# Two-layer transformer block with mixtures of experts: the last two expert steps multiplied down in plain fp32 onto rows, and two selection tiles made by ScalarE

## What was changed

The down products of steps 32 and 33 are plain fp32 products, with 128 tokens of `hh` as the stationary operand and the unsplit weights in `rec` as the moving one, so that their sums lie on rows of tokens, two tiles in bank 0 and two in bank 2. The copies and splits of `hh` into high and low parts of these two steps are gone. The sum of the steps before them is copied with the bias and turned, as before, now ahead of step 33's down products, and VectorE adds the turned sums, the residual and the two rows' banks one after the other. Step 33's silu, gating and weighting go in two halves of 256 columns. The router product of step 33 stands ahead of its gate products, and sequence 0's turns stand behind its up products. The second sequence is stored in two pieces of two tiles.

In the gather, the selections of tiles 6 and 7 of the first four experts are made by ScalarE: four squares of (slot minus column number) and then relu(1 minus square). Between them it makes its two copies of the turned slots. TensorE takes all eight tiles and the selections' scores ahead of the two products that spread the slots.

```diff
--- before.py
+++ after.py
...
@@ -47,6 +47,8 @@
 NSTEP = len(STEPS)
 ONSET = {b: min(k for k in range(NSTEP) if STEPS[k][1] == b) for b in range(B)}
 LAST = {b: max(k for k in range(NSTEP) if STEPS[k][1] == b) for b in range(B)}
+PLAIN = 2
+FOLDED = NSTEP - PLAIN
 GW = 3 * P + P
 REC = GW + 2
 EPS = 1e-5
@@ -63,6 +65,7 @@
 RING = 8
 
 RESIDUAL_ROUNDS = (5, 6)
+SQUARED = (6, 7)
 SECOND_PICKS = {0: (0, 2), 1: (2, 5), 2: (5, T)}
 VGROUPS = ((0, 4), (4, HBLK))
 SHIFTS = [28, 24, 20, 16, 12, 8, 4, 0]
@@ -305,6 +308,10 @@
 
         SLOT_BANKS = (5, 1)
         ROW_BANKS = (4, 0)
+
+        def by_token(i):
+
+            return bank[:, 2 * i // TB * 2, i * P:(i + 1) * P]
 
         def second_bank(e):
             return 4 if e < E0 - 1 else 0
@@ -355,10 +362,10 @@
             for n in range(3, PAIRS):
                 sp.wait_ge(Z["split_ready"], n - 2)
                 sp.dma_start(rec[:, n % 3, :], rec_d[n]).then_inc(Z["rec_ready%d" % (n % 3)], 16)
-            for b in range(B):
-                sp.wait_ge(Z["out_ready"], b + 1)
-                sp.dma_start(out_d[:, b * TB:(b + 1) * TB], out[:, b * TB:(b + 1) * TB]).then_inc(Z["stored"], 16)
-            sp.wait_ge(Z["stored"], 16 * B)
+            for n, (t0, t1) in enumerate(((0, TB), (TB, TB + 2), (TB + 2, T))):
+                sp.wait_ge(Z["out_ready"], n + 1)
+                sp.dma_start(out_d[:, t0:t1], out[:, t0:t1]).then_inc(Z["stored"], 16)
+            sp.wait_ge(Z["stored"], 16 * 3)
 
 
         @block.gpsimd
@@ -790,9 +797,9 @@
                 counted = bank[:, (3, 2)[n], 0:T * E0].rearrange("p (t e) -> p t e", t=T)
                 return dve.scalar_tensor_tensor(work[:, n], counted, -NOSLOT, gteq[:, n], ALU.add, ALU.mult)
 
-            numbered(0).then_inc(Z["above_ready"], 1)
+            chain[0] += 1
+            numbered(0).then_inc(Z["dve_chain"], 1)
             link(numbered(1))
-            dve.wait_ge(Z["above_ready"], 1)
             dve.tensor_tensor(slot[:, :, :], work[:, 0], work[:, 1], ALU.add).then_inc(Z["slot_ready"], 1)
             dve.wait_ge(Z["slot_ready"], 1)
 
@@ -820,7 +827,8 @@
                                          ALU.mult, ALU.subtract).then_inc(Z["olo_ready"], 1)
 
             for t in range(T):
-                picks(0, t)
+                if t not in SQUARED:
+                    picks(0, t)
             pick_turned(0, 0)
             pick_turned(0, 1)
             for e in range(E0):
@@ -991,16 +999,43 @@
             gated(7)
             low_hidden(6)
             weighted(7)
-            for k in range(8, NSTEP):
+            def last_gated(h):
+
+                k, cs = NSTEP - 1, slice(h * S // 2, (h + 1) * S // 2)
+                dve.wait_ge(Z["sil_ready"], k + 1 + h)
+                dve.wait_ge(Z["up_psum"], k + 1)
+                dve.scalar_tensor_tensor(gu[:, k % 2, cs], bank[:, 2 + k % 2, cs], bias[:, STEPS[k][0] % SPLITS, 1:2],
+                                         sil[:, k % 2, cs], ALU.add, ALU.mult).then_inc(Z["gu_ready"], 1)
+
+            def last_weighted(h):
+
+                k, cs = NSTEP - 1, slice(h * S // 2, (h + 1) * S // 2)
+                n = sum(u > 0 for u, _ in STEPS)
+                dve.wait_ge(Z["upw_psum"], n)
+                dve.wait_ge(Z["gu_ready"], n + h)
+                dve.tensor_tensor(hh[:, k % 2, cs], gu[:, k % 2, cs], bank[:, 5 - k % 2, cs], ALU.mult)\
+                    .then_inc(Z["hh_ready"], 1)
+
+            def added(n, t0, t1, src, to):
+
+                dve.wait_ge(Z["outT_psum"], n)
+                return dve.tensor_tensor(out[:, t0:t1, :].rearrange("p t d -> p (t d)"), src,
+                                         to[:, t0:t1, :].rearrange("p t d -> p (t d)"), ALU.add)
+
+            for k in range(8, NSTEP - 1):
                 gated(k)
-                low_hidden(k - 1)
+                if k <= FOLDED:
+                    low_hidden(k - 1)
                 weighted(k)
-            low_hidden(NSTEP - 1)
-            for b in range(B):
-                dve.wait_ge(Z["outT_psum"], b + 1)
-                dve.tensor_tensor(out[:, b * TB:(b + 1) * TB, :].rearrange("p t d -> p (t d)"), bank[:, 6 + b, :],
-                                  x3[:, b * TB:(b + 1) * TB, :].rearrange("p t d -> p (t d)"), ALU.add)\
+            for h in range(2):
+                last_gated(h)
+                last_weighted(h)
+            added(1, 0, TB, bank[:, 6, :], x3).then_inc(Z["out_ready"], 1)
+            link(added(2, TB, T, bank[:, 7, :], x3))
+            for h in range(2):
+                added(3 + h, TB + 2 * h, TB + 2 * h + 2, bank[:, 2 * h, h * S // 2:(h + 1) * S // 2], out)\
                     .then_inc(Z["out_ready"], 1)
+
 
 
         @block.scalar
@@ -1186,11 +1221,32 @@
 
             act.wait_ge(Z["warm_done"], 1)
             act.activation(warm[:, :], neghalf[:, 0:1], ACT.Gelu_apprx_tanh).then_inc(Z["warm_done"], 1)
-            for b in range(B):
+            def squared(t):
+
+                for j in range(E0 // 2):
+                    ins = act.activation(pick[:, t, j, :], const("iota"), ACT.Square, scale=-1.0, bias=slot[:, t, j:j + 1])
+                ins.then_inc(Z["picked"], 1)
+
+            def picks_squared(t):
+
+                act.wait_ge(Z["picked"], 2 * SQUARED.index(t) + 1)
+                to = pick[:, t, 0:E0 // 2, :].rearrange("p e s -> p (e s)")
+                act.activation(to, f32(to), ACT.Relu, scale=-1.0, bias=onesrow[:, 0:1]).then_inc(Z["picked"], 1)
+
+            def slots_copied(b):
+
                 act.wait_ge(Z["slotT_psum"], b + 1)
                 if b == 0:
                     act.wait_ge(Z["cleared"], 2)
                 act.copy(slotT[0:E0, b * S:(b + 1) * S], bank[0:E0, 3 + b, :]).then_inc(Z["slotT_ready"], 1)
+
+            act.wait_ge(Z["slot_ready"], 1)
+            squared(SQUARED[0])
+            slots_copied(0)
+            picks_squared(SQUARED[0])
+            slots_copied(1)
+            squared(SQUARED[1])
+            picks_squared(SQUARED[1])
 
             def gathered(g):
 
@@ -1280,6 +1336,15 @@
                 act.activation(sil[:, k % 2, :], bank[:, k % 2, :], f, bias=bias[:, STEPS[k][0] % SPLITS, 0:1])\
                     .then_inc(Z["sil_ready"], 1)
 
+            def silu_half(k, h):
+
+                if h == 0:
+                    act.wait_ge(Z["hh_ready"], k - 1)
+                    act.wait_ge(Z["gate_psum"], k + 1)
+                cs = slice(h * S // 2, (h + 1) * S // 2)
+                act.activation(sil[:, k % 2, cs], bank[:, k % 2, cs], ACT.Silu, bias=bias[:, STEPS[k][0] % SPLITS, 0:1])\
+                    .then_inc(Z["sil_ready"], 1)
+
             def high_hidden(k):
                 act.wait_ge(Z["hh_ready"], k + 1)
                 if k >= 2:
@@ -1287,7 +1352,7 @@
                 act.copy(hhi[:, k % 2, :], hh[:, k % 2, :]).then_inc(Z["hhi_ready"], 1)
 
             def result(b):
-                act.wait_ge(Z["down_done"], LAST[b] + 1)
+                act.wait_ge(Z["down_done"], min(LAST[b], FOLDED - 1) + 1)
                 act.activation(yT[:, b * S:(b + 1) * S], bank[:, 6 + b, :], ACT.Identity, bias=const("bd_s"))\
                     .then_inc(Z["yT_ready"], 1)
 
@@ -1328,11 +1393,13 @@
             high_hidden(5)
             silu(7)
             high_hidden(6)
-            for k in range(8, NSTEP):
+            for k in range(8, NSTEP - 1):
                 silu(k)
-                high_hidden(k - 1)
+                if k <= FOLDED:
+                    high_hidden(k - 1)
             result(0)
-            high_hidden(NSTEP - 1)
+            for h in range(2):
+                silu_half(NSTEP - 1, h)
             result(1)
 
 
@@ -1772,7 +1839,10 @@
                 if g and t0 == 0 and t1:
                     pe.wait_ge(Z["ygT_ready"], 2 * g)
                 for t in range(t0, t1):
-                    pe.wait_ge(Z["pick_ready"], T * g + t + 1)
+                    if g == 0 and t in SQUARED:
+                        pe.wait_ge(Z["picked"], 2 * SQUARED.index(t) + 2)
+                    else:
+                        pe.wait_ge(Z["pick_ready"], T * g + t + 1 - g * len(SQUARED))
                     to = pick[:, t, g * n:(g + 1) * n, :].rearrange("p e s -> p (e s)")
                     pe.matmul(bank[:, 0, :], yhi[:, t, :], to, start=(t == 0), stop=False)
                     ins = pe.matmul(bank[:, 0, :], ylo[:, t, :], to, start=False, stop=(t == T - 1))
@@ -1852,11 +1922,10 @@
 
             gather(0, 0, 1)
             slots_turned(1)
-            gather(0, 1, 5)
+            gather(0, 1, T)
+            gather_scores(0)
             slots_of(0, 0)
-            gather(0, 5, T)
             slots_of(0, 1)
-            gather_scores(0)
             for e in range(E0 + 2):
                 if e < E0:
                     first_layer(e)
@@ -2013,8 +2082,8 @@
                 pe.matmul(d, whi[:, r, w], hhi[:, k % 2, :], start=(k == ONSET[b]), stop=False, skip_group_check=True)
```

(34 more changed lines are left out.)

## The program it belongs to

```python
# second step: each of 8 experts takes its 128 best tokens
vals, idx = jax.lax.top_k(scores.T, k)          # k = 128
y = xf[flat_idx].reshape(k, n, d)               # gather, then a layernorm
h = gelu(jnp.einsum('knd,nfd->knf', y, fc1s) + b1s)
out = (jnp.einsum('knf,ndf->knd', h, fc2s) + b2s) * kept_w[..., None]
xf = xf.at[flat_idx].add(out.reshape(k * n, d)) # scatter
...
# fourth step: 32 experts of width 64, the best 8 of each token weighted, and a shared one
shared = jnp.dot(silu(jnp.dot(x, Wg_s) + bg_s) * (jnp.dot(x, Wu_s) + bu_s), Wd_s) + bd_s
gate = silu(jnp.einsum('th,ehi->eti', x, Wg) + bg[:, None, :])
up = jnp.einsum('th,ehi->eti', x, Wu) + bu[:, None, :]
down = jnp.einsum('eti,eih->eth', gate * up, Wd) + bd[:, None, :]
routed = jnp.einsum('te,eth->th', w_full, down)
x = x + (shared + routed)
```

## Where the time went without the edit

| | before |
|---|---|
| median of 3 executions | 239.96 us (239.8 to 240.47) |
| the profiled execution's own time | 240.11 us |
| span in its trace | 238.3 us |
| PE (TensorE products) busy | 220.3 us, 92% of the span |
| DVE (VectorE) busy | 172.0 us, 72% |
| ACT (ScalarE) busy | 126.9 us, 53% |
| chain that ended last | PE 73%, DVE 15%, ACT 5%, issue 3%, DMA 1%, POOL 1% |

### Its profile

One profiled execution on the slowest core, in us unless ns is written; L12 is line 12 of the kernel. 1 busy time (PEld: TensorE's weight loads), 2 busy tenths in 40 slices (PEclk: granted clock), 3 DMA queues, 4 the chain that ended last, 5 costly groups with the idle time before them and its releaser, 6 DMA issues.

```text
span 238.3 us, 3709 instructions
## 1 busy us (share of the span) xinstructions
PE 220.3 (92%) x1208; PEld 154.3 (65%) x1216; DVE 172.0 (72%) x431; ACT 126.9 (53%) x262; POOL 89.2 (37%) x136
## 2 busy tenths in 40 slices
PE   8879998999998779998999998998999999999993
PEld 3346544654565246686788967665888888888861
DVE  2689776662388878795451798888888888888873
ACT  2426557678523452532535675975545455454551
POOL 5235998020849800000680303243533543453000
PEclk9999999999999999999999999999999999999998
DMA  6416769100000000000051000000113112200002
GB/s 224 131 44 182 274 138 368 71 0 0 4 0 0 0 1 3 0 3 0 13 166 46 0 3 1 0 0 0 47 45 88 45 50 68 64 0 0 3 0 88
DMA packets 6152, 12.92 MB, mean 54 GB/s; under 512 B 1139, under 2 KB 2259, under 8 KB 5878
## 3 DMA queue, kind: packets, MB, share of 16 engines
q1 hardware_dynamic: 5302, 11.91, 16.2%
q10 hardware_dynamic: 832, 0.78, 1.1%
HBM read 10.78 MB, written 0.52 MB: 47 GB/s over the span
## 4 chain that ended last, share of the span: by engine, by line
PE 73%; DVE 15%; ACT 5%; issue 3%; DMA 1%; POOL 1%; DVEq 0%; another core or an unknown queue 0%; ACTq 0%; POOLq 0%
PE bank L1979 6%; PE bank L1983 6%; PE bank L1980 6%; PE bank L1342 6%; PE bank L1482 5%; PE bank L1468 5%; PE bank L1423 4%; PE bank L1829 3%; PE bank L2016 3%; PE bank L2013 3%; PE bank L1816 3%; DVE att L746 3%; PE bank L2014 3%; PE bank L1994 3%; DVE smax L599 2%
## 5 line engine op out<-in xcount | busy, mean ns | idle before, releaser
L1280 ACT ACTIVATE arena_d<-bank,bias 128x512 f32<-128x512 f32 x34 | 23.4, 687 | 31.1 <-PE bank L1983 31.1
L935 DVE SCALAR_TENSOR_TENSOR arena_d<-bank,bias,arena_d 128x512 f32<-128x512 f32 x34 | 25.4, 750 | 10.2 <-ACT arena_d L1280 10.1
L599 DVE TENSOR_REDUCE smax<-bank 128x3 f32<-128x462 f32 (+2 forms) x44 | 25.2, 620 | 8.4 <-PE bank L1423 8.3
L1101 ACT ACTIVATE arena_c<-bank 128x512 f32<-128x512 f32 x40 | 22.6, 598 | 10.2 <-PE bank L1482 5.3
L1979 PE MATMUL bank<-arena_b 128*128 128x512 f32 x68 | 27.0, 397 | 0.4 <-DVE arena_d L946 0.4
L1983 PE MATMUL bank<-arena_b 128*128 128x512 f32 x68 | 26.6, 392 | 0.0
L1980 PE MATMUL bank<-arena_b 128*128 128x512 f32 x68 | 26.5, 389 | 0.0
L494 POOL CAST arena_b<-rec 128x512 fp32r<-128x512 f32 x17 | 13.4, 788 | 28.5 <-PE bank L2016 28.5
L946 DVE TENSOR_TENSOR arena_d<-arena_d,bank 128x512 f32<-128x512 f32 x32 | 21.8, 682 | 0.6 <-PE bank L1994 0.3
L1287 ACT CAST arena_a<-arena_d 128x512 fp32r<-128x512 f32 x34 | 20.8, 611 | 2.0 <-DVE arena_d L946 2.0
L953 DVE TENSOR_TENSOR arena_a<-arena_d,arena_a 128x512 fp32r<-128x512 f32 x30 | 21.0, 700 | 0.7 <-ACT arena_a L1287 0.7
(11 more groups left out here) (262 smaller groups left out, 485.2 us busy)
## 6 DMA issues: line engine op xcount, KB each, us to landing
rec<-in_rec SPq DMA_DIRECT2D x17, 257.0 KB, 2.7
arena_d<-in_fc SPq DMA_DIRECT2D x1, 2048.0 KB, 8.8
fc<-in_fc SPq DMA_DIRECT2D x1, 2048.0 KB, 7.7
arena_a<-yhi SPq DMA_DIRECT2D x14, 64.0 KB, 2.0
x<-in_x SPq DMA_DIRECT2D x2, 256.0 KB, 4.3
out<-x SPq DMA_DIRECT2D x2, 256.0 KB, 2.0
arena_a<-ylo SPq DMA_DIRECT2D x7, 64.0 KB, 2.0
pack<-in_pack ACTq DMA_DIRECT2D x1, 382.0 KB, 5.0
```

What stands on the lines that cost most here:

```text
L599: dve.tensor_reduce(dst, src, AX.X, ALU.max).then_inc(Z["max_done"], 1)
L935: dve.scalar_tensor_tensor(to[:, k % 2, :], bank[:, 2 + k % 2, :], bias[:, u % SPLITS, 1:2], sil[:, k % 2, :], ALU.add, ALU.mult).then_inc ...
L1101: act.activation(pT[:, n % RING, :], bank[:, 3 + n % 2, :], ACT.Exp, scale=float(DH) ** -0.5)\
L1280: act.activation(sil[:, k % 2, :], bank[:, k % 2, :], f, bias=bias[:, STEPS[k][0] % SPLITS, 0:1])\
```

## Timing with the edit

Change in run time: -0.9%.

| | before | after |
|---|---|---|
| median | 239.88 us | 237.82 us |
| lowest to highest, 4 executions each | 239.76 to 240.47 | 237.79 to 237.93 |
| the profiled execution's span | 238.3 us | 236.0 us |
| PE / DVE / ACT busy | 220.3 / 172.0 / 126.9 us | 220.3 / 170.4 / 129.8 us |

The ratio is 0.991, interval 0.9893 to 0.9927: about 2.06 us less.

A forecast was written before the change was run, and what follows sets the result against it. A serial chain at the end was taken to set the time: its last addition at 234.6 instead of 235.86 us (minus 1.3), the store and the gather minus 0.1 each; predicted 238.5 us, range 237.8 to 239.2.

The forecast's parts named there:

- The split, and the bias copy and turns behind the last product, leave the chain at the end: End of kernel: split (0.63 us), low part, bias copy and turns leave the serial chain; TensorE work takes their place.
- TensorE's work behind the gate products takes 5.12 us: Step 33, from gate products' end at 229.02: router, up, down and plain products and turns sum to 5.12 us, so 234.1.
- TensorE's last product sets the end, and one half-width addition follows it: End of kernel: after TensorE's products at 234.1, one addition of about 0.45 us ends at 234.6 instead of 235.86.
- `hh` is ready at about 231.8 and in time: Step 33: gated hidden values are ready at about 231.8 us, in time for the plain down products.
- The smaller last store gives 0.1 us: Final store, after the last addition: its smaller size may give back 0.1 us more.
- The gather gains 0.1 us: Gather: tile 7 at about 96.2 against 96.39 us; gain 0.1 to 0.2, moved slot products may eat it; counted minus 0.1.
- The way to a slower end: square or relu need a table load: ScalarE in the gather: loads for these and gelu, 1.28 us each, delay the first expert some 2.5, giving 241.0; slower 0.04.

## Looking back

### Why it came out 2.06 us faster and not 1.5

The measured gain is that of the last two expert steps' down products, the ones that multiply the gated hidden values `hh` back to the features. As plain fp32 products onto rows of tokens they need neither the split of `hh` nor a bias copy and turns behind the last product. With those two steps split again and step 33's gating in one piece, and all else of the change at the end kept, the kernel took 240.41 us; with the whole change it took 237.82, and with the gating alone in one piece 237.92. As executions of one kernel differ in their first 14 us, some times are counted from the slots: from the start of VectorE's addition that makes the gather's slot numbers. Counted so, with the products split again the last addition ended 2.27 us later than with the whole change (145.12 and 142.85); 0.23 us of this are the last turns, which ran at a lower clock in that run. The change at the end alone moved it 1.86 us ahead of where it was before; the change in the gather alone took 239.91 us, a ratio of 1.0003. Which of the two steps carries how much was not tried.

The prediction had the direction and what leaves the chain, and sized the gain at 1.5 us (238.5 us); the 237.82 us lie at the lower edge of its range of 237.8 to 239.2. Step by step:

- **The split, and the bias copy and turns behind the last product, leave the chain at the end.** This held. Before, the chain behind `hh` went through ScalarE's split, three down products, ScalarE's copy, four turns and an addition; after, the profile's chain is VectorE's additions. The copy and turns of the earlier steps' sums are still close to it: VectorE's second addition starts at 232.25 us of the trace, 0.04 behind the end of the turns.
- **TensorE's work behind the gate products takes 5.12 us.** This step failed, and it is most of the miss. The prediction added the lengths of groups of products: 0.60 for four turns, 1.16 for four plain products. A group's length holds the whole length of its last record, which the next group overlaps. One record of 128 columns lasts 0.275 us, but the records follow each other by 0.111, so eight end 0.89 to 0.90 after the group ahead, and four turns 0.43 to 0.54. The row of 1.16 us besides began behind a wait, together with its first weight load; in a queue the same group lasts 1.05. From the last up product's end to the last plain product's end it was 3.46 us instead of the 4.21 counted, 0.75 less. The Trainium skill, "TensorE: Matmul & The Clock Gate", section "Back-to-back issue gap", says the same of a stream: the spacing, set by weight load and product together, is what counts, about 81 ns at 128 columns. This trace agrees that the spacing counts; for these fp32 records it is 111 ns.
- **TensorE's last product sets the end, and one half-width addition follows it.** This failed too, by 0.17 us the other way. VectorE has three additions to make one after the other and comes to the last one 0.21 us after TensorE is done: 0.62 us pass from the last product's end to the last addition's, instead of 0.45. One unneeded product of 512 columns ahead of the last plain ones made them end later and left the last addition where it was (142.81 us from the slots, against 142.85), with no slack left.
- **`hh` is ready at about 231.8 and in time.** It came at 231.67 of its trace, which counted from the slots is 0.2 us later than the prediction's time (140.79 and 140.58). It was not late for its products, which began at 232.05. Without the halves of step 33's gating it came 0.34 us earlier behind the up products and the end did not move, since the turned sums came no earlier. The turns wait for ScalarE's bias copy, which the prediction's sum does not hold: after the change it ended at 231.50, the turns began at 231.56, and they cost 0.54 us instead of 0.43.
- **The smaller last store gives 0.1 us.** It gives 0.15: with one store for the second sequence the span ended 2.44 us behind the last addition, with two 2.29.
- **The gather gains 0.1 us.** It gains nothing. Counted from the slots, ScalarE's second tile was ready at 5.04 us (95.92 less 90.88; four squares took 1.28 us, not the 1.14 counted, and a relu 0.72, not 0.6), and VectorE's eighth before at 5.17. The last gather product started 0.12 us earlier, but the products that spread the slots stood behind it now, between the gather and the first layer, as the prediction had allowed for: the first gelu came at 7.87 instead of 7.89. And VectorE's first comparison of turned slots began 1.68 us later (6.76 us behind the slots, before 5.08). VectorE's comparisons for the second expert ended at 9.59 instead of 9.62, and the second layer began at 9.96 instead of 9.98.
- **The way to a slower end: square or relu need a table load.** It did not happen: no load stands between the squares at 91.14 and the first gelu at 98.75. The Trainium skill, "ScalarE: Activation LUTs", section "Table sets: the hidden batching unit", says that cheap functions such as relu are in every set; the trace agrees for relu and shows the same for square beside gelu.

The sum: the predicted end of the last addition, 143.38 us behind the slots, was 0.53 too late: TensorE's groups are 0.75 shorter, the last addition ends 0.17 later behind them, and the up products ended 0.06 later than counted. 1.79 us at the last addition and 0.15 at the store make 1.94 of the 2.06 us. The rest is within what executions of one kernel differ by.

### What to carry to other kernels

Size a group of products by the distance between the ends of two groups that stand in one queue, not by the group's own length, which counts its last record's whole length again each time. At the end of a kernel a slower but direct form (unsplit operands, sums already on the rows of the store) can beat a faster one that needs a split ahead and a copy and turns behind it, if the turns of all earlier sums can be done before. These need work to stand under: here four plain products of 0.89 us covered most of a bias copy of 0.69. Time won in a stage counts only if the next wait comes off it too: look at what ends that wait before moving work there.

### What the runs showed of the hardware

With the down products of the last two steps split again, the last turns took 0.90 us; in the kernel before they took 0.67. The windows of that run (us, window's length, then busy time and count of PE, PEld, DVE, ACT and POOL, then the granted clock, DMA share and GB/s):

```profile
234.40:234.80 0.40, 0.17 (x2) 0.17 (x3) 0.00 (x0) 0.17 (x1) 0.00 (x0) 1.00 0.09 36
234.80:235.20 0.40, 0.40 (x4) 0.31 (x3) 0.00 (x0) 0.00 (x0) 0.00 (x0) 0.65 1.01 384
235.20:235.60 0.40, 0.31 (x2) 0.00 (x0) 0.05 (x1) 0.00 (x0) 0.00 (x0) 0.50 0.64 236
```

The granted clock fell to 0.50, the lower of the two levels (1.2 GHz), while the turns ran. TensorE had waited for 0.74 us ahead of step 33's first down product and 0.78 us ahead of these turns. In the profiled execution of before, with waits of 0.30 and 0.78 us at the same two places, it was still 1.00 there. All ten executions with the split show a mean granted clock of 0.991 to 0.997, and those of before beside them 0.996 to 1.000. Whether the longer wait or the moment made the difference was not tried.

Executions of the same kernel differ by up to 0.7 us, and most of that is there at 14 us: with step 33's gating in one piece a copy of ScalarE that no kernel here changes started at 14.96 us, the slots came at 91.56, and the execution took 238.42; with one unneeded product ahead of the last plain ones these were 14.25, 90.91 and 237.79. Effects under half a microsecond had to be read from the trace against a mark, as four times could not show them.
